# Recurrence layer: output rows scaled ahead of the projection, residual added by TensorE, eviction on ScalarE

### What does this kernel compute?

```python
def _L2_conv_ref(x, Wk, Wv, Wr, Wo, ln_g, ln_b, w_decay, u):
    B, C, H, W = x.shape
    xs = jnp.transpose(x.reshape(B, C, H * W), (0, 2, 1))
    k = jnp.einsum('btc,dc->btd', xs, Wk)
    v = jnp.einsum('btc,dc->btd', xs, Wv)
    r = jnp.einsum('btc,dc->btd', xs, Wr)
    real_w = -jnp.exp(w_decay)
    x_fwd = wkv_scan(real_w, u, k, v)
    x_bwd = jnp.flip(wkv_scan(real_w, u, jnp.flip(k, 1), jnp.flip(v, 1)), 1)
    h = jax.nn.sigmoid(r) * (0.5 * (x_fwd + x_bwd))
    mu = jnp.mean(h, axis=-1, keepdims=True)
    var = jnp.var(h, axis=-1, keepdims=True)
    h = (h - mu) * jax.lax.rsqrt(var + LN_EPS) * ln_g + ln_b
    out = jnp.einsum('btc,dc->btd', h, Wo)
    return jnp.transpose(out, (0, 2, 1)).reshape(B, C, H, W)
...
x = x + _L2_conv_ref(_gn(x), ...)
```

### What does the change do?

- The rows h of a block are multiplied by one over the deviation on VectorE, in SBUF and in place, before the projection. Before, the product of the projection was multiplied in PSUM.
- TensorE adds the residual: each result begins with a matmul of the identity with the tile of x, and the projection accumulates on it.
- ScalarE evicts the result with the bias into the tile of x. Before, VectorE did it together with the residual.
- The three results of a block move one frame later, to units 1 to 3 of the next frame, and the statistics of the block to units 3, 4 and 0. The frames take three more units in all.
- For the first pair, x is loaded and stored by tiles of 128x512 and not by blocks of three.
- The matrix of means shrinks to two blocks, and an identity of 128x128 is loaded.

The diff, cut to its core:

```diff
-    FINAL_UNITS = FRAME * STEPS + 3
+    FINAL_UNITS = FRAME * STEPS + 6
...
-        ones = sb("ones", [P, 3, P])
+        ones = sb("ones", [P, 2, P])
+        ident = sb("ident", [P, P])
...
             def load_x_again(i, b):
-                if i < pairs - 1:
-
-                    sp.wait_ge(stored, (i * STEPS + b) * 16)
-                    sp.wait_ge(out_seen, (i * STEPS + b) * TILES)
                 sp.dma_start(x_at(i, b), rows[i, :, :, piece(b)]).then_inc(x_again_in[b % 2], 16)
 
             def store_result(i, b):
                 sp.wait_ge(out_ready, i * BLOCKS + 3 * (b + 1))
                 sp.dma_start(out_rows[i, :, :, piece(b)], x_at(i, b)).then_inc(stored, 16)
 
+            def load_x_tile(i, m):
+                b, t = divmod(m, TILES)
+                if b:
+
+                    sp.wait_ge(stored, (i * BLOCKS + m - 2) * 16)
+                    sp.wait_ge(out_seen, i * BLOCKS + m - 2)
+                sp.dma_start(x_again[:, t, :], rows[i, :, t, piece(b)]).then_inc(x_tile_in[t], 16)
+
+            def store_tile(i, m):
+                b, t = divmod(m, TILES)
+                sp.wait_ge(out_ready, i * BLOCKS + m + 1)
+                sp.dma_start(out_rows[i, :, t, piece(b)], x_again[:, t, :]).then_inc(stored, 16)
+
             def final_traffic(i):
                 load_h(i, 0)
                 load_h(i, 1)
-                load_x_again(i, 0)
-                for b in range(STEPS):
-                    store_result(i, b)
-                    if b + 2 < STEPS:
-                        load_h(i, b + 2)
-                    if b + 1 < STEPS:
-                        load_x_again(i, b + 1)
+                for m in range(TILES):
+                    load_x_tile(i, m)
+                for m in range(BLOCKS):
+                    store_tile(i, m)
+                    if m % TILES == TILES - 1 and m // TILES + 2 < STEPS:
+                        load_h(i, m // TILES + 2)
+                    if m + TILES < BLOCKS:
+                        load_x_tile(i, m + TILES)
 
...
-            sp.wait_ge(stored, (pairs - 1) * STEPS * 16)
+            sp.wait_ge(stored, (pairs - 1) * BLOCKS * 16)
...
                 b, f = divmod(v, FRAME)
+                if b > 0 and f >= 2:
+                    evict(i, b - 1, f - 2)
 
                 def deviation(b, image):
                     for half in (slice(0, 64), slice(64, 128)):
...
                                              ACT.Exp, scale=-0.5)
                     ins.then_inc(rs_ready, 1)
 
-                if f == 0 and b > 0:
+                if b == STEPS and f:
+                    return
+                if f == 0 and 0 < b <= STEPS:
                     deviation(b - 1, 1)
                     act.wait_ge(rs_ready, i * 4 * STEPS + 4 * (b - 1) + 3)
                     act.activation(spread[:, MIDDLE, :], spread[:, MIDDLE, :], ACT.Exp, scale=-0.5).then_inc(rs_ready, 1)
-                elif b == STEPS:
+                elif b > STEPS or b == STEPS and f == 0:
                     return
                 elif f == 1:
                     act.wait_ge(h_again_in[b % 2], (i * STEPS // 2 + b // 2 + 1) * 16)
...
                     act.activation(spread[:, MIDDLE, :], spread[:, MIDDLE, :], ACT.Ln).then_inc(rs_ready, 1)
                     act.wait_ge(rs_ready, i * 4 * STEPS + 4 * b + 1)
                     deviation(b, 0)
+
+            def evict(i, b, t):
+                m = b * TILES + t
+                act.wait_ge(out_made, i * BLOCKS + m + 1)
+                act.activation(x_at(i, b)[:, t, :], out_ps[:, m % 2, :], ACT.Identity, bias=col[:, OB, t:t + 1]).then_inc(out_ready, 1)
 
...
-            def channels(bank, w, t, of):
-
-                pe.matmul(bank, w[:, BLOCK[t, t], :], of(t), start=True, stop=False)
+            def channels(bank, w, t, of, first=True):
+
+                pe.matmul(bank, w[:, BLOCK[t, t], :], of(t), start=first, stop=False)
...
             def result(i, b, t):
                 m = b * TILES + t
 
+                pe.wait_ge(scaled, i * BLOCKS + b * TILES + min(t + 2, TILES))
+                if i < pairs - 1:
+                    pe.wait_ge(x_tile_in[t], (i * STEPS + b + 1) * 16)
+                else:
+                    pe.wait_ge(x_again_in[b % 2], (b // 2 + 1) * 16)
                 pe.wait_ge(out_ready, i * BLOCKS + max(m - 1, 0))
-                channels(out_ps[:, m % 2, :], wo, t, lambda s: h_again[:, b % 2, s, :]).then_inc(out_made, 1)
+                bank = out_ps[:, m % 2, :]
+                pe.matmul(bank, ident[:, :], x_at(i, b)[:, t, :], start=True, stop=False)
+                channels(bank, wo, t, lambda s: h_again[:, b % 2, s, :], first=False).then_inc(out_made, 1)
 
...
-                    ins = pe.matmul(stat_ps[half, which, :], ones[:, s, half], of[:, s, :], start=False, stop=True)
+                    ins = pe.matmul(stat_ps[half, which, :], ones[:, 0, half], of[:, s, :], start=False, stop=True)
...
             def final(i, v):
                 b, f = divmod(v, FRAME)
-                if f == 1 and b > 0:
-                    result(i, b - 1, 2)
-                if b < STEPS:
-                    if f in (1, 2):
-                        statistic(i, b, f - 1)
-                    elif f in (3, 4):
-                        result(i, b, f - 3)
+                if b > 0 and 1 <= f <= TILES:
+                    result(i, b - 1, f - 1)
+                if b < STEPS and f in (1, 2):
+                    statistic(i, b, f - 1)
 
...
-            def final_result(i, b, t):
-                m = b * TILES + t
+            def scale(i, b, t):
+                rows = h_again[:, b % 2, t, :]
 
                 dve.wait_ge(rs_ready, i * 4 * STEPS + 4 * b + (2, 4, 3)[t])
-                if t == 0:
-                    dve.wait_ge(x_again_in[b % 2], (i * STEPS // 2 + b // 2 + 1) * 16)
-                dve.wait_ge(out_made, i * BLOCKS + m + 1)
-                dve.tensor_tensor(out_ps[:, m % 2, :], out_ps[:, m % 2, :], spread[:, t, :], ALU.mult).then_inc(scaled, 1)
-                dve.wait_ge(scaled, i * BLOCKS + m + 1)
-                dve.scalar_tensor_tensor(out=x_at(i, b)[:, t, :], in0=out_ps[:, m % 2, :], scalar=col[:, OB, t:t + 1],
-                                         in1=x_at(i, b)[:, t, :], op0=ALU.add, op1=ALU.add).then_inc(out_ready, 1)
-
-                dve.wait_ge(out_ready, i * BLOCKS + m + 1)
+                dve.tensor_tensor(rows, rows, spread[:, t, :], ALU.mult).then_inc(scaled, 1)
+
+            def see(i, b, t):
+                dve.wait_ge(out_ready, i * BLOCKS + b * TILES + t + 1)
                 dve.bn_stats(raw_seen[:, i, t, b, :], x_at(i, b)[:, t, :]).then_inc(out_seen, 1)
 
             def final(i, v):
                 b, f = divmod(v, FRAME)
-                if f < TILES and b > 0:
-                    final_result(i, b - 1, f)
-                elif f == 3 and b < STEPS:
-                    dve.wait_ge(squared, i * 2 * STEPS + 2 * b + 2)
-                    var = spread[:, MIDDLE, :]
-                    dve.scalar_tensor_tensor(out=var, in0=mean_sq, scalar=-1.0, in1=stat_ps[:, 1, :],
-                                             op0=ALU.mult, op1=ALU.add).then_inc(var_ready, 1)
-                    dve.wait_ge(var_ready, i * 2 * STEPS + 2 * b + 1)
-                    dve.tensor_scalar(var, var, 0.0, 4.0 * LN_EPS, ALU.max, ALU.add).then_inc(var_ready, 1)
+                if f == 0 and b > 1:
+                    see(i, b - 2, 2)
+                if f == 0 and 0 < b <= STEPS:
+                    scale(i, b - 1, 0)
+                    scale(i, b - 1, 1)
+                elif f == 1 and 0 < b <= STEPS:
+                    scale(i, b - 1, 2)
+                elif f >= 3:
+                    if b > 0:
+                        see(i, b - 1, f - 3)
+                    if f == 3 and b < STEPS:
+                        dve.wait_ge(squared, i * 2 * STEPS + 2 * b + 2)
+                        var = spread[:, MIDDLE, :]
+                        dve.scalar_tensor_tensor(out=var, in0=mean_sq, scalar=-1.0, in1=stat_ps[:, 1, :],
+                                                 op0=ALU.mult, op1=ALU.add).then_inc(var_ready, 1)
+                        dve.wait_ge(var_ready, i * 2 * STEPS + 2 * b + 1)
+                        dve.tensor_scalar(var, var, 0.0, 4.0 * LN_EPS, ALU.max, ALU.add).then_inc(var_ready, 1)
 
```

More of the change, by code:

```diff
@@ L1335, in wkv_layer @@
         x_again_in, stored = [sem("x_again_in0"), sem("x_again_in1")], sem("stored")
+        x_tile_in = [sem(f"x_tile_in{t}") for t in range(TILES)]
         def piece(b):
@@ L1347, in wkv_layer @@
         out_seen, handed_on = sem("out_seen"), sem("handed_on")
-        LOADS = 10
+        LOADS = 11
         @block.sync
@@ L1358, in _ @@
             sp.dma_start(ones[:, :, :], par["image_mean"].rearrange("t p n -> p t n")).then_inc(par_in, 16)
+            sp.dma_start(ident[:, :], par["ident"]).then_inc(par_in, 16)
             for c, name in ((LNG, "ln_g"), (LNB, "ln_b"), (WD, "w_decay"), (U, "u")):
@@ L1425, in _ @@
```

(6 more changed lines are left out.)

### What does the profiler show before the change?

How to read it: one execution, slowest core, us unless ns; L and a number is a source line. 1 busy time by engine, 2 the same in 40 slices (tenths; PEclk the granted TensorE clock), 3 DMA queues, 4 the chain that set the end, 5 groups by cost and what they waited for, 6 DMA issues and landing times. The chain is left out here.

```text
span 2693.8 us, 62835 instructions; the slowest of 8 cores (2668.4 to 2693.8 us)
## 1 busy us (share of the span) xinstructions
PE 1993.1 (74%) x26252; PEld 1429.2 (53%) x26252; DVE 2107.2 (78%) x4484; ACT 1626.9 (60%) x2493; POOL 401.4 (15%) x915
## 2 busy tenths in 40 slices
PE   3899999999999999558584646444676563875765
PEld 2899999999999855357272211121211121255553
DVE  5888989999999347564844999998999999665554
ACT  4988999999999422144340666555657565525432
POOL 2443444444444100010000000000000000000000
PEclk9889999999999989788686867776888786988777
DMA  8766666666666512530445000121121214760135
GB/s 271 235 218 224 235 235 237 237 238 237 235 237 235 183 63 94 163 101 1 152 165 177 0 22 13 59 77 52 35 71 66 75 50 147 250 190 1 59 129 164
DMA packets 117163, 379.84 MB, mean 141 GB/s; under 512 B 10256, under 2 KB 23184, under 8 KB 114064
## 3 DMA queue, kind: packets, MB, share of 16 engines
q1 hardware_dynamic: 109968, 363.24, 40.2%
q10 hardware_dynamic: 6912, 12.59, 1.2%
HBM read 312.44 MB, written 63.36 MB: 140 GB/s over the span
## 5 line engine op out<-in xcount | busy, mean ns | idle before, releaser
L273 ACT ACTIVATE stat_patches<-stat_patches,stat_shift,stat_rstd 128x384 f32<-128x384 f32 x1024 | 635.3, 692 | 88.0 <-POOL stat_shift L259 87.7
L412 DVE BATCH_NORM_STATS2 stat_raw<-stat_patches 64x6 f32<-64x384 f32 x1024 | 489.6, 535 | 24.5 <-DMA stat_patches<-patches 24.4
L302 PE MATMUL stat_conv_ps<-stat_patches,held 128*64 128x64 f32 x12288 | 420.8, 226 | 7.8 <-ACT stat_patches L273 4.0
L302 PEld LDWEIGHTS stat_conv_ps<-stat_patches,held 128*64 128x64 f32 x12288 | 391.0, 141 | 13.3 <-ACT stat_patches L273 5.0
L319 PE MATMUL stat_gram_ps<-stat_y 128*128 128x129 f32 x2048 | 301.5, 291 | 0.0
L319 PEld LDWEIGHTS stat_gram_ps<-stat_y 128*128 128x128 f32 x2048 | 252.0, 193 | 17.7
L1468 ACT ACTIVATE wkv_own<-wkv_gap,wkv_col 128x512 f32<-128x512 f32 x96 | 69.2, 721 | 264.5 <-DVE wkv_gap L1711 259.0
L279 ACT ACTIVATE stat_y<-stat_conv_ps 128x384 f32<-128x384 f32 x256 | 218.3, 853 | 12.4 <-PE stat_conv_ps L302 11.8
L446 DVE COPY stat_y<-stat_conv_ps 128x384 f32<-128x384 f32 x256 | 211.1, 825 | 7.4 <-PE stat_conv_ps L302 7.4
L257 POOL TENSOR_TENSOR stat_rstd<-stat_var,stat_half 128x8 f32<-128x8 f32 x128 | 213.2, 1665 | 10.7
L1733 DVE TENSOR_TENSOR_SCAN wkv_past<-wkv_own,wkv_past,wkv_gap 128x512 f32<-128x512 f32 x168 | 214.6, 1278 | 0.0
(11 more groups left out here) (269 smaller groups left out, 4063.8 us busy)
## 6 DMA issues: line engine op xcount, KB each, us to landing
stat_patches<-patches SPq DMA_DIRECT2D x256, 768.0 KB, 4.6
f_again<-after SPq DMA_DIRECT2D x24, 768.0 KB, 5.7
held<-after SPq DMA_DIRECT2D x20, 768.0 KB, 8.6
after<-wkv_h ACTq DMA_DIRECT2D x48, 256.0 KB, 2.0
wkv_h_again<-after SPq DMA_DIRECT2D x16, 768.0 KB, 5.9
after<-f_again SPq DMA_DIRECT2D x12, 768.0 KB, 5.6
out<-f_again SPq DMA_DIRECT2D x12, 768.0 KB, 6.5
held<-L_toeplitz SPq DMA_DIRECT2D x1, 6144.0 KB, 24.6
```

The lines of the kernel that those rows point to most:

```text
L273: ins = act.activation(at, at, ACT.Relu, bias=shift[:, n // 2 % 2, k:k + 1], scale=rstd[:, n // 2 % 2, k:k + 1])
L302: ins = pe.matmul(conv_ps[64 * image:64 * image + 64, b % BANKS, PATCHES * c:PATCHES * (c + 1)], toeplitz[:, CHUNK * (s % CHUNKS) + GROUP ...
L412: ins = dve.bn_stats(raw[:, s % 2, image * JOBS + g, :], patches[0:64, s % BUFFERS, image, GROUP * g:GROUP * (g + 1), :].rearrange("p c n ...
```

### How long did it take before?

| | |
|---|---|
| time, median of 3 runs | 2686.48 us (2683.11 to 2689.76) |
| profiled execution: time / span of its slowest core | 2695.63 / 2693.8 us |
| busy, share of the span: PE / DVE / ACT / POOL | 74% / 78% / 60% / 15% |
| recurrence layer, second pair's units, 1880 to 2240 us: DVE / ACT / PE busy | 356.71 / 232.52 / 227.27 us |
| second pair's output alone, 2290 to 2366 us: DVE / ACT / PE busy | 49.71 / 38.93 / 63.77 us |
| TensorE clock granted in those two stretches | 0.84 / 1.00 |

### Faster or slower?

The edit cost 2.4% of the run time.

The change made the kernel slower: the ratio of the times is 1.0236, 95% interval 1.0217 to 1.0255. The time was 2750.20 us (2746.99 to 2752.14), and the profiled execution took 2752.14 us where that of the kernel before took 2695.63.

A forecast was written before the change was run, and what follows sets the result against it. VectorE was taken to bound the second pair's recurrence, a chain through all engines that pair's own output; 44 us for the loop plus 6 drain minus 9 gain, plus 5 clock, gave 2732 us, range 2706 to 2762.

The forecast's parts named there:

- The loop without the clock: Second pair's output alone: TensorE's line of 12.4 us plus ScalarE and VectorE make 17.6 us a block, 44 us over seven.
- the emptier TensorE may lose some clock, 5 more: TensorE, with more idle time after the change, may run at a lower clock: 5 us more in the whole time.
- The gain in the full stage: Second pair's recurrence beside first pair's output: residual pass off VectorE, 18.0 us, about half lost to waits: gain 9 us.
- That delay: The next pair's first loads wait for stores some units later; counted among waits returning about half of 18.0 us.
- The drain of the last block: End of second pair's output: last block drains through three results instead of three VectorE triples, 6 us more.
- The strongest way to the other side: Next block's statistics and variance run ahead of results: bare loop near 11.3 us, 18 us gained, 2668 us; faster had 0.06.

### Why was the prediction right, and where its terms were off?

The forecast was slower, 2732 us with a range of 2706 to 2762. The kernel took 2747 to 2752 us, inside the range, and the mechanism was the one foreseen; two terms of the sum were mis-sized, both in the direction of a smaller loss than came.

- **Main cause.** With the scaling ahead of the projection, a block's projection can't start before its own deviation is made, and TensorE's written order puts the next block's statistics among and behind those results. In the second pair's output, which runs alone at the layer's end, everything became one chain, and the period of a block went from 11.28 to 20.42 us. It was shown from two sides. With that pair's output alone put back the kernel took 2681.27 us, 0.9983 of the time before. With all the moved work left in place, its order changed (next block's statistics ahead of the results, evictions spread out) and a third buffer added, the period was 12.20 us and the kernel took 2692.86 us, 1.0010 of the time before. The work that was moved adds 0.92 us to a loop of 11.28; the chain that it was put into added the other 8.2. Which part of the new order gives back how much was not run apart.
- **The loop without the clock: right.** The forecast had a block go once through all of TensorE's results and statistics and then wait for ScalarE and VectorE: 12.4 us (its terms add up to 12.34) and 5.2, 17.6 in all. With useless matmuls in TensorE's gap, which take the clock's loss away, the period measured 17.75 us, 12.30 of it the results and statistics. The identity matmul that adds the residual was put at 0.9 us each; leaving it out saved 3.37 us a loop, which is 0.84 us a pass if the one of the three that ran at half the clock is counted twice.
- **The step that failed most: "the emptier TensorE may lose some clock, 5 more".** TensorE waits 5.27 us in every loop, and the whole first result after that wait ran at a granted clock of 0.50. That is 2.67 us a loop, and not 5 in all. With five useless matmuls in the gap the clock was 1.00 and the kernel took 2732.61 us; the layer gave back 18.8 us, 16.0 of them (core 1) in the six loops that had such matmuls ahead of them and 2.7 in the last block's drain. The Trainium skill, page "TensorE: Matmul & The Clock Gate", section "HAM oscillation — how this bites in real kernels", describes a loop in which every burst of matmuls starts at the low clock because of the wait for a transfer ahead of it. This trace agrees, though its wait is one for scaled rows: 5.28 us for a result that takes about 2.6 at the full clock. The waits of 1.58 us in the loop before had left it at 1.00.
- **The gain in the full stage: too large.** While the second pair runs through the recurrence, 9 us were expected from the residual pass taken off VectorE (24 times 751 ns, 18.0 us) less about half in waits. At the last scan it was 10.0 us, from 19.9 us less work and 9.9 more idle time, with 12.0 us of new waits of the scaling for ScalarE's exponential in it. But the wait for the second pair's first rows ended 14 us after their issue, ScalarE stood 13.32 us before them and VectorE 7.04 us, so that 3.1 us were left at the last gating. That delay had been named; it was priced too low.
- **The drain of the last block: right but for the clock.** 6 us more were expected; from the last logarithm to the next layer it took 20.6 us where 11.8 were needed before, 8.8 more. With useless matmuls in TensorE's gap it took 17.9, 6.1 more than before.
- **The strongest way to the other side** was that the next block's statistics and variance run ahead of the results, for 2668 us. In the kernel as changed they don't. Where that order was built, the loop came to 12.20 us and the time to that of before, not below: TensorE is then busy for 73.00 of 73.00 us, with three identities a block more than it had.

On core 1 of both profiles the seven loops, from the second pair's first logarithm to its last, grew from 82.5 to 143.2 us, by 60.7, the drain by 8.8; less the 2.5 us by which this core reached its last gating sooner that is 67 us, by which its layer grew (882.5 to 949.6). The median over the cores grew by 64.4 us, and the ratio of 1.0236 is 63 us.

### What carries over to other kernels?

Before work is moved from one engine to another, find out whether the stretch in question is bound by an engine or by a chain: the same edit took 3.1 us off where VectorE was full and added 66.6 us (93.4 to 160.0) where the blocks ran as a chain. When a normalisation is moved ahead of a matmul, the matmul moves behind the statistics, so the next block's statistics should be written ahead of it, with a buffer that lets them start; the run that got the loss back had both. Price TensorE's work after a wait such as these 5.27 us from rows that follow such a wait, and not from back-to-back rows.

### What did the runs show of the hardware?

- A stretch in which TensorE waited 5.27 us in every 20.42 us loop had a mean granted clock of 0.83, made of 0.50 for the result behind the wait and 0.99 after it. With a wait of 0.98 us left behind 4.46 us of useless matmuls it was 1.00, and the kernel with this added work was the faster one: 2732.61 us, against 2747 to 2752 without it.
- A multiplication of 128x512 on VectorE took as long in SBUF (683 ns) as in PSUM (691 ns in the kernel before), so that scaling the rows earlier cost VectorE nothing by itself.
- A load of 768 KB, issued 0.48 us behind one of half of the next layer's input, was waited for until 14 us after its issue; the median of the sixteen such loads, from issue to landing, was 5.8 us. In the kernel before, with 10.49 us between the two, ScalarE came to it without a wait.
